# Spread weight products, own rows on ScalarE, and a second convolution added by transfers, in an eight-core transformer block

## What was changed

Seven things. (1) The weight products: `c1` pieces go through four staging buffers over the first eight unit beats (1, 1, 2, 2, 3, 3, 2, 2), `c2` pieces through two others, one a beat over sixteen beats. (2) In the quantizing chain VectorE's 64-wide multiply-and-max is replaced by a two-wide maximum reduction against a constant, its scaling product by a three-operand one that carries the factor, and ScalarE scales the 64 scales. (3) From row 9 on, ScalarE makes the normalised own row in `proj`, and GpSimd does so before. (4) `xn2` gets two more buffers from row 8 on. (5) The loads of ring 1 move from the last eight `proj` beats to unit beats 1 to 4. (6) In `conv2` the bias matmul goes; ScalarE copies the result out, and a transfer with addition puts it onto `d_oa`. (7) GpSimd adds the second convolution's bias to the loaded tile in `down`. The plan's costs of the beats change too.

```diff
 make_plan:
-            cd += 4.2 if a < T_own // 2 else 0.8
+            cd += 2.8 if a < T_own // 2 else 0.8
         elif kind == 'conv2':
-            cd += 5.6
-            cp += 5.0
+            cd += 6.9
+            cp += 5.6
 ...
-    for k in [2, 4] + [3] * 4 + [2] * 7:
+    for k in [1, 1, 2, 2, 3, 3, 2, 2]:
+        c1_loads[b - 1 if f else b - 3] = list(range(f, f + k))
+        c1_ops[b] = list(range(f, f + k))
 ...
+    for m in range(16):
+        c2_loads[first_beat['unit'] + m] = m
+        c2_ops[first_beat['unit'] + 1 + m] = m
+    xn2_buf = [t % 2 if t < 8 else t % 4 for t in range(T_own)]
 sync_program:
-                if a >= 8:
-                    ring_load(1, (a - 8,))
 ...
+            if kind == 'unit' and a[0] == 0 and 1 <= a[1] <= 4:
+                ring_load(1, (2 * a[1] - 2, 2 * a[1] - 1))
 scalar_program:
                 engine.activation(mag[sl][:], val[sl][:], AF.Abs, scale=P22
                                   ).then_inc(A_abs, 1)
+                engine.activation(scl[sl][:], scl[sl][:], AF.Copy, scale=SC6
+                                  ).then_inc(A_scl, 1)
 ...
+        def own_x(t):
+            ...
+            engine.activation(x1[t % 3][:], xo[xo_buf[t]][:], AF.Identity,
+                              bias=own_n[:, t:t + 1], scale=own_r[:, t:t + 1]
+                              ).then_inc(A_own, 1)
 ...
+        def conv2_out(t):
+            if t >= 2:
+                ac.wait_ge(L_ob[t % 2], 16 * (t // 2))
+            ...
+            for hh in range(2):
+                ac.wait_ge(P_c2, 2 * t + hh + 1)
+                engine.copy(oat[t % 2][:, hh * 512:(hh + 1) * 512], B[6 + hh][:]
+                            ).then_inc(A_oa, 1)
 vector_program:
-            engine.tensor_reduce(scl[sl][:].unsqueeze(2), blk(val[sl][:]), AX.X, ALU.max,
+            engine.tensor_reduce(tops[:, :, 0:1], blk(val[sl][:]), AX.X, ALU.max,
                                  apply_absolute_value=True).then_inc(V_max, 1)
             ve.wait_ge(V_max, it.q)
-            engine.tensor_scalar(scl[sl][:], scl[sl][:], SC6, 1e-12, ALU.mult, ALU.max
-                                 ).then_inc(V_scl, 1)
-            ve.wait_ge(V_scl, it.q)
-            engine.reciprocal(inv[sl][:], scl[sl][:]).then_inc(V_inv, 1)
+            engine.tensor_reduce(scl[sl][:].unsqueeze(2), tops[:], AX.X, ALU.max
+                                 ).then_inc(V_top, 1)
+            ve.wait_ge(V_top, it.q)
+            engine.reciprocal(iv[:], scl[sl][:]).then_inc(V_inv, 1)
             ve.wait_ge(V_inv, it.q)
-            engine.tensor_tensor(blk(val[sl][:]), blk(val[sl][:]),
-                                 inv[sl][:].unsqueeze(2).broadcast_to([128, 64, QB]),
-                                 ALU.mult).then_inc(V_u, 1)
+            engine.scalar_tensor_tensor(blk(val[sl][:]), blk(val[sl][:]), UP6,
+                                        iv[:].unsqueeze(2).broadcast_to([128, 64, QB]),
+                                        ALU.mult, ALU.mult).then_inc(V_u, 1)
 ...
-            elif kind == 'conv2':
-                for hh in range(2):
-                    ...
-                    ve.wait_ge(L_oat[a % 2], 16 * (a // 2 + 1))
-                    engine.tensor_tensor(oat[a % 2][:, cs], B[6 + hh][:], oat[a % 2][:, cs],
-                                         ALU.add).then_inc(V_oa, 1)
             elif kind == 'down':
                 ...
-                    ve.wait_ge(L_yo[a % 4], 16 * (a // 4 + 1))
+                    ve.wait_ge(G_yb, a + 1)
 gpsimd_program:
+        def conv2_add(t):
+            gp.wait_ge(A_oa, 2 * t + 2)
+            ...
+            engine.dma_start(d_oa[t * 128:(t + 1) * 128, :], oat[t % 2][:],
+                             accum_op=ALU.add).then_inc(L_ob[t % 2], 16)
 ...
+        def y_bias(t):
+            gp.wait_ge(L_yo[t % 4], 16 * (t // 4 + 1))
+            gp.wait_ge(L_c2w, 16)
+            engine.tensor_tensor(yo[t % 4][:], yo[t % 4][:], c2w[:], ALU.add).then_inc(G_yb, 1)
 tensor_program, conv2:
-                                      stop=False)
-                    engine.matmul(B[6 + hh][:], ones1[:], gc2b[:, hh * 512:(hh + 1) * 512],
-                                  start=False, stop=True).then_inc(P_c2, 1)
+                                           stop=m == 15)
+                    mm.then_inc(P_c2, 1)
```

More of the change, by code:

```diff
@@ L21 @@
 SC6 = (1.0 + 2.0 ** -22) / 6.0
+UP6 = 6.0 / (1.0 + 2.0 ** -22)
+LEAST = 6e-12
 P22 = 2.0 ** 22
@@ L26 @@
 NSLOT = 4
-SLOTB = 8704
+SLOTB = 8448
 OG0 = 12
@@ L409, in build_nc @@
     nall = lin('nall', [128, 16], F32)
+    tops = lin('tops', [128, 64, 2], F32)
+    inv = [lin(f'inv{i}', [128, 64], F32) for i in range(2)]
     kvbd = lin('kvbd', [128, 1024], BF16)
@@ L452, in build_nc @@
     zz = [at(f'zz{i}', [128, 512], F32, A0 + (140 + 2 * i) * KB) for i in range(2)]
-    xn2 = [at(f'xn2_{i}', [128, C], BF16, A0 + (144 + 2 * i) * KB) for i in range(2)]
+    xn2 = [at(f'xn2_{i}', [128, C], BF16, A0 + (144 + 2 * i if i < 2 else 132 + 2 * i) * KB)
+           for i in range(4)]
     x1 = [at(f'x1_{i}', [128, C], F32, A0 + (148 + 4 * i) * KB) for i in range(3)]
@@ L464, in build_nc @@
     oat = [at(f'oat{i}', [128, C], F32, A0 + (152 + 4 * i) * KB) for i in range(2)]
-    cst = [at(f'cst{i}', [128, C], F32, A0 + (136 + 4 * i) * KB) for i in range(6)]
+    cst = [at(f'cst{i}', [128, C], F32, A0 + o * KB)
+           for i, o in enumerate((140, 144, 136, 148, 152, 156))]
     quarter = [[4 * kc + u for kc in range(8)] for u in range(4)]
@@ L578, in x2T_load @@
         def x2T_load(g):
-            sp.wait_ge(L_xn2[0], 16 * (2 * g + 2))
-            sp.wait_ge(L_xn2[1], 16 * (2 * g + 2))
+            for t in range(4 * g, 4 * g + 4):
+                sp.wait_ge(L_xn2[xn2_buf[t]], xn2_use[t])
             if g:
@@ L610, in hqT_load, with c1_load @@
                                  transpose=True).then_inc(L_hT[g % 2], 16)
[L612 to L622, removed]
+        def c1_load(f):
+            k = f % 4
+            if f >= 4:
+                sp.wait_ge(A_c1, f - 3)
+            elif k == 0:
                 sp.wait_ge(V_oz, NQ)
-            elif k == 2:
-                sp.wait_ge(L_xn2[0], 16 * (T_own // 2))
-                sp.wait_ge(L_xn2[1], 16 * (T_own // 2))
+            elif k <= 2:
+                for m in range(2 * k - 2, 2 * k):
+                    sp.wait_ge(L_xn2[m], xn2_all[m])
             else:
@@ L688, in sync_program @@
                     x2T_load(a // 4 + 1)
-            for f in fold_loads.get(b, []):
-                cw_load(f)
+            for f in c1_loads.get(b, []):
+                c1_load(f)
+            if b in c2_loads:
+                c2_load(c2_loads[b])
+            if kind == 'unit' and a[0] == 0 and 1 <= a[1] <= 4:
+                ring_load(1, (2 * a[1] - 2, 2 * a[1] - 1))
             if kind == 'drain' and a == 0:
@@ L954, in scalar_program @@
                         ac.wait_ge(V_oz, NQ)
-                        ac.wait_ge(L_xn2[0], 16 * (T_own // 2))
-                        ac.wait_ge(L_xn2[1], 16 * (T_own // 2))
+                        for k in range(4):
+                            ac.wait_ge(L_xn2[k], xn2_all[k])
                         ac.wait_ge(G_xo, T_own)
[L958 to L962, removed]
+                        ac.wait_ge(A_c1, 16)
                     ac.wait_ge(L_const[2], 16)
@@ L974, in scalar_program @@
                                  ).then_inc(L_y[a % 4], 16)
-            for f in fold_ops.get(b, []):
-                if f < 16:
-                    c1_fold(f)
+            for f in c1_ops.get(b, []):
+                c1_fold(f)
             if b:
@@ L1059, in add_x1 @@
                 ve.wait_ge(P_pj, 2 * t + hh + 1)
-                ve.wait_ge(G_n, t + 1)
+                if t < 9:
+                    ve.wait_ge(G_n, t + 1)
+                else:
+                    ve.wait_ge(A_own, t - 8)
                 engine.tensor_tensor(x1[t % 3][:, cs], B[4 + hh][:], x1[t % 3][:, cs], ALU.add
@@ L1065, in scale_xn2 @@
             ve.wait_ge(A_r2, t + 1)
-            engine.tensor_scalar(xn2[t % 2][:], x1[t % 3][:], ssq[:, t:t + 1], None, ALU.mult
+            engine.tensor_scalar(xn2[xn2_buf[t]][:], x1[t % 3][:], ssq[:, t:t + 1], None, ALU.mult
                                  ).then_inc(V_xn2, 1)
@@ L1258, in gpsimd_program @@
         engine.memset(eps5[:], 1e-5).then_inc(G_init, 1)
+        engine.memset(tops[:], LEAST).then_inc(G_init, 1)
         engine.memset(kvbd[:], 0.0).then_inc(G_init, 1)
         engine.memset(ksbd[:], 0.0).then_inc(G_init, 1)
-        for v in vext[:2]:
-            engine.memset(v[:], 1.0).then_inc(G_init, 1)
+        engine.memset(vext[0][:], 1.0).then_inc(G_init, 1)
         gp.wait_ge(L_k[5], 16)
@@ L1272, in gpsimd_program @@
         gp.wait_ge(A_fold0, 4)
-        engine.memset(vext[2][:], 1.0).then_inc(G_init, 1)
+        for v in vext[1:]:
+            engine.memset(v[:], 1.0).then_inc(G_init, 1)
         for it in items[:NSLOT + 2]:
@@ L1281, in gpsimd_program @@
```

(21 more changed lines are left out.)

130 lines of the change are left out of this document (69 added, 61 removed).

## The program it belongs to

```python
xn = _layernorm(x)                                   # x: (2, 8192, 1024)
# attention block on xn
n1 = _rmsnorm(xn, scale1); q, k, v = split(n1 @ qkv_w.T)      # 16 heads of 64
q, k = exp(-0.5*q*q), exp(-0.5*k*k)
kv = einsum('bhnd,bhne->bhde', k, v)
z = 1/(einsum('bhnd,bhd->bhn', q, k.sum(2)) + 1e-6)
attn = einsum('bhnd,bhde,bhn->bhne', q, kv, z) @ proj_w.T + proj_b
x1 = xn + gamma*attn
xn2 = _rmsnorm(x1, scale2)
hdd = gelu(xn2 @ conv1_w.T + conv1_b)                # 2048 wide
a = x1 + gamma*(hdd @ conv2_w.T + conv2_b)
# feed-forward block on xn; Q = blockwise FP4 round trip, blocks of 16:
#   scale = max(max|block|/6, 1e-12); grid(|x/scale|)*sign*scale
h = silu(Q(xn) @ Q(w_gate).T) * (Q(xn) @ Q(w_up).T)  # 2816 wide
f = Q(h) @ Q(w_down).T
y = x + a + f
```

## Where the time went without the edit

| | |
|---|---|
| runs, us | 1443.42, 1450.87, 1454.32 (median 1450.87) |
| profiled execution, us | 1457.07; span of its slowest core 1455.4 |
| spans of the 8 cores, us | 1428.1 to 1455.4 |
| TensorE matmul busy | 1331.6 us, 91% |
| VectorE busy | 1041.5 us, 72% |
| ScalarE busy | 697.3 us, 48% |
| GpSimd busy | 522.2 us, 36% |
| granted TensorE clock, mean | 0.977 |
| DMA | 248.39 MB, mean 171 GB/s |

### Its profile

The page is one execution under the profiler, slowest core; times in us unless marked ns, Lnnn a source line. Parts: engine busy times, 40 slices in busy tenths (PEclk is TensorE's granted clock), DMA queues, the critical chain, the costliest instruction groups (busy, mean ns, idle before and its releaser), DMA issues.

```text
span 1455.4 us, 20574 instructions; the slowest of 8 cores (1428.1 to 1455.4 us)
## 1 busy us (share of the span) xinstructions
PE 1331.6 (91%) x6370; PEld 610.9 (42%) x6496; DVE 1041.5 (72%) x1256; ACT 697.3 (48%) x1025; POOL 522.2 (36%) x467
## 2 busy tenths in 40 slices
PE   2999999989999998988797979999999998999998
PEld 1444444444444443333342434444444465444444
DVE  4697897888999955987589998898889876011111
ACT  4677678667888767764362432254225421300000
POOL 3234343444332431668346653344244422000000
PEclk9999999999999999999899989999999999999999
DMA  9998879878543359879855527325442278995981
GB/s 290 278 220 216 232 223 224 245 241 247 159 136 102 116 165 179 189 209 229 225 209 137 160 78 173 106 91 130 105 136 75 73 151 166 177 187 124 180 174 73
DMA packets 281195, 248.39 MB, mean 171 GB/s; under 512 B 233200, under 2 KB 233216, under 8 KB 281088
## 3 DMA queue, kind: packets, MB, share of 16 engines
q1 hardware_dynamic: 242064, 113.85, 39.2%
q0 software_dynamic: 30960, 108.05, 23.5%
q10 hardware_dynamic: 8064, 25.17, 5.7%
HBM read 127.46 MB, written 64.49 MB: 132 GB/s over the span
## 4 chain that ended last, share of the span: by engine, by line
PE 43%; DVE 19%; DMA 14%; issue 13%; ACT 4%; SPq 3%; POOL 3%; DVEq 0%; ACTq 0%; POOLq 0%
PE ps L1470 14%; PE ps L1517 8%; PE ps L1499 7%; PE ps L1488 5%; DVE val L1042 5%; DMA val<-w_gate 4%; DVE scl L1027 4%; PE ps L1317 3%; DMA val<-w_up 3%; DMA xn2d<-xn 3%; PE ps L1350 2%; SPq L608 2%; DVE scl L1030 2%; DVE inv L1033 2%; POOL out L1194 2%
## 5 line engine op out<-in xcount | busy, mean ns | idle before, releaser
L1317 PE MATMUL ps<-w,xT 128*128 128x512 bf16 x1997 | 454.7, 381 | 29.7 <-ACT vext L791 10.0
L1194 POOL TENSOR_TENSOR out<-val,scl 128x1024 bf16<-128x1024 f32 x126 | 246.0, 1953 | 523.2 <-DVE val L1045 523.0
L1470 PE MATMUL ps<-rg,xqT 128*128 128x512 bf16 (+1 forms) x1512 | 317.9, 369 | 30.3 <-DVE val L1138 28.6
L1317 PEld LDWEIGHTS ps<-w,xT 128*128 128x128 bf16 x2048 | 196.7, 98 | 261.9 <-issue 43.3
L1470 PEld LDWEIGHTS ps<-rg,xqT 128*128 128x128 bf16 x1536 | 151.5, 100 | 192.2 <-issue 48.0
L1035 DVE TENSOR_TENSOR val<-val,inv 128x1024 f32<-128x1024 f32 x126 | 185.0, 1469 | 13.8 <-DVE inv L1033 0.9
L815 ACT ACTIVATE mag<-val 128x1024 f32<-128x1024 f32 x126 | 132.5, 1052 | 106.7 <-DVE val L1035 104.4
L1045 DVE SCALAR_TENSOR_TENSOR val<-mag,val 128x1024 f32<-128x1024 f32 x126 | 167.9, 1332 | 13.8 <-DVE val L1042 0.9
L1027 DVE TENSOR_REDUCE scl<-val 128x64 f32<-128x1024 f32 x126 | 152.0, 1206 | 31.3 <-DMA val<-w_gate 15.8
L1042 DVE SCALAR_TENSOR_TENSOR val<-mag,val 128x1024 f32<-128x1024 f32 x126 | 160.8, 1276 | 11.0 <-ACT mag L815 11.0
L1517 PE MATMUL ps<-wd,hqT 128*128 128x512 bf16 x689 | 153.2, 382 | 3.8 <-DMA hqT<-hqd 3.1
(11 more groups left out here) (92 smaller groups left out, 1209.2 us busy)
## 6 DMA issues: line engine op xcount, KB each, us to landing
xb<-x_all SPq DMA_DIRECT2D x64, 512.0 KB, 5.7
cst<-conv_wT SPq DMA_DIRECT2D x32, 512.0 KB, 5.7
val<-w_gate POOLq DMA_DIRECT2D x22, 512.0 KB, 6.5
val<-w_up POOLq DMA_DIRECT2D x22, 512.0 KB, 6.2
val<-w_down POOLq DMA_DIRECT2D x22, 512.0 KB, 5.4
hqd<-out POOLq DMA_DIRECT2D x44, 256.0 KB, 2.9
xo<-x_all SPq DMA_DIRECT2D x16, 512.0 KB, 5.8
oad<-xo POOLq DMA_DIRECT2D x16, 512.0 KB, 5.9
```

The source lines that it names most:

```text
L1194: engine.tensor_tensor(blk(out[sl][:]), blk(val[sl][:]), scl[sl][:].unsqueeze(2).broadcast_to([128, 64, QB]), ALU.mult).then_inc(G_out, 1)
L1317: mm = engine.matmul(bank[:], xt[:, kc, i * 128:(i + 1) * 128], wq_[part, kc][:, hh * 512:(hh + 1) * 512], start=kc == 0, stop=kc == 7)
L1470: mm = engine.matmul(bank[:, 0:w], xqT[kc][:, t * 128:(t + 1) * 128], ring[occ % 2][m][kc][:, 0:w], start=kc == 0, stop=kc == 7)
```

## Timing with the edit

The kernel now needs 3.7% less time.

The changed kernel takes 1393.58 us (median of 4 runs, 1390.12 to 1398.11), the kernel before 1447.46 us beside it: ratio 0.9625, 95% interval 0.957 to 0.968, 54 us less. The forecast was 1412 us with a range of 1388 to 1440 us. The profiled execution has a span of 1394.7 us on its slowest core.

What follows compares the result with a forecast made beforehand. The kernel was taken as bound by TensorE, other engines counting only where it idles or its clock sags, from projection to first convolution. 23 + 12 + 7 - 4 = 38 us off, about 1412 us, 8 in 10 between 1388 and 1440.

Steps and rivals of the forecast that it cites:

- The unit beats and the weight products: Projection to first convolution: one weight product per GpSimd beat, unit beat near 7 us, about 23 of 28.6 us back.
- VectorE's new operations: Projection to first convolution: replacements for scaling product (1,469 ns) and small operation (467 ns), shorter by 0.4 us together per item.
- The bias matmuls: Second convolution: 32 bias matmuls leave, each worth a pipelined slot of 0.22 us, not its 384 ns: 7 us.
- The projection: Projection: four xn2 buffers, own rows partly on ScalarE, ring loads moved out give back about 12 of 25.3 us.
- What was taken off: Ring loads compete with staged convolution weights in first unit beats; ScalarE gains small operations and 32 copies: 4 us off.
- The way to the other side: Second convolution: ScalarE waits for slow adding transfers, 14 beats at 4 us each, 1470 us; chance of slower 0.05.

## Afterwards

### Why the prediction was right on the side and short on the size

The kernel fell from 1447.46 to 1393.58 us, ratio 0.9625; 1412 us was forecast, from a sum of 38 us off the 1450.87 us measured before it, and 54 us came. The main cause is that VectorE is held up less by GpSimd: with the weight products bunched again and VectorE's small multiply-and-max back, the kernel took 1428.58 us, ratio 0.9877, which is 36 of the 54 us (ratios are to the kernel before on the same chip). Put back alone, each of three parts costs about the same ratio: the small operation (0.9758 with it back), the bunched weight products (0.9759) and the 32 bias matmuls of the second convolution (0.9758), each 0.013, or 19 us of 1447. The old projection costs 0.008, 12 us, with an interval (0.962 to 0.9794) that also holds no cost. The intervals reach 0.003 to 0.009 to either side and the costs sum to more than 54 us, so the last us are not to be added up. The stretches named below are times between the first matmuls of two stages, medians over cores 4 to 7 of one profiled execution of each kernel; a few us in them are noise.

**The unit beats and the weight products: the mechanism right for part of the wait, the place half right.** It was said that TensorE's 28.6 us of waits for VectorE's gate-times-up product lie between the projection and the first convolution and come from VectorE being stretched when GpSimd works off two or three products in a beat, and that spreading the products brings a unit beat near 7 us and gives back 23 us. The waits fell to 8.6 us, but 11.0 of the 28.6 us lay behind the start of the first convolution. With the products bunched again, on both ScalarE and GpSimd, the kernel took 1414.56 us; 4 us of its loss lie between the first unit and the first convolution and 11 us between there and the first matmul of the second convolution, and the waits came back only to 13.9 us, on a core where they were 28.6 us before and 8.6 after. The granted clock from the first unit to the first convolution (median of the eight cores) was 0.895 before, 0.965 after and 0.93 with the products bunched, so part of the gain there is clock. The part that belongs to the products shows in the timelines: the scaling product that takes 1.22 us alone took 5.58 us behind two of GpSimd's products and 3.24 us behind one, and ended 1.09 us after GpSimd in both. This agrees with the Trainium skill, "SBUF — State Buffer", section "Who interferes with whom": a VectorE instruction with two inputs in SBUF contends with a GpSimd instruction that reads SBUF, and the shared ports are an exclusive lock. A beat with one product takes 9.4 us, not near 7: one product still adds its 2.4 us. And 10.8 of the 28.6 us, on the core where they were read, come before GpSimd's first weight product. Of these, 8.6 us stand behind ScalarE, which waited 8.64 and 3.05 us for the stores of the last rows of xn2 and made the first gate value of the units only 17 us after TensorE's first unit matmul, against 4.1 to 4.4 us on all cores of the changed kernel. So a part of what was put down to the products is the projection's.

**VectorE's new operations: the step that failed.** It was said that other engines count only from the projection to the first convolution, and that VectorE's two new operations are shorter by 0.4 us together there; the 64 key and value beats and the convolution beats got nothing for them. The traces show the pair shorter by only 181 + 49 = 230 ns in the mean (467 to 286 and 1,469 to 1,420), the three-operand product hardly at all. But what counted is where the 181 ns sit. The multiply-and-max takes 195 ns alone and up to 3,095 ns beside GpSimd; the reduction takes 285 to 288 ns always. On one core of the kernel before, 33 of the 126 multiply-and-max operations took over 0.4 us, and each ended 0.04 to 0.07 us after an operation of GpSimd. The Trainium skill, "SBUF — State Buffer", section "Who interferes with whom", says that on trn2 `tensor_reduce` never contends with GpSimd while `tensor_scalar` can, and the durations agree. The three kernels that have the multiply-and-max back (one of them the whole old chain) and otherwise the changed code in the keys and values take 495.1 to 497.4 us there, the seven that have the reduction 484.9 to 492.9 us, means 496.0 and 488.9: about 7 us. Put back alone it costs 5 us more in the convolutions and 2 in the projection, most of the 18 us that the whole old chain costs in these stretches. In the keys and values TensorE waits for ScalarE and not for VectorE: the median over the cores of its waits for two of ScalarE's operations was 12.1 us before, 3.9 after and 10.6 with the small operation back, and ScalarE, which works in order, waited for VectorE's row statistics for 68, 30 and 55 us. A kernel with the same code there as the changed one waited 48 us, so this path is read from waits and not separated by a run. The wrong step was to read a mean of 467 ns as a cost of the operation, when its median is 196 ns and the rest is waiting, and to put the stages outside the middle of the kernel at nothing.

**The bias matmuls: right place, half the size.** Each was priced as one pipelined slot of 0.22 us, 7 us in all. With only the bias matmuls back the stretch from the first convolution to the last stage grew by 13.4 us, 0.42 us for each, and the starts in the timeline give 0.40 us: 3.86 us for sixteen matmuls and the bias against 3.46 us for sixteen. So a matmul with one row of weights between matmuls of 128 rows took nearly two slots. The Trainium skill, "TensorEngine Tiling (Array Packing)", section "Key Properties", says that a change of the tiling mode drains TensorE; the spacing here fits that, but no run changed the shape of the bias matmul to prove it. Taking VectorE out of the second convolution, with the loads that it needed, was worth a further 5 to 6 us (494.1 us with the whole old second convolution, 488.4 us with the bias matmuls alone), which the sum left out; these two were measured on different chips.

**The projection: 12 us forecast, 8 to 12 measured.** It was said that four buffers for xn2, own rows partly on ScalarE and the ring loads moved out give back 12 us. With the old projection back its own stretch was 8.3 us longer, and the ratio 0.9707. ScalarE's wait for the stores of xn2 was 25.3 us before, 1.9 after, and 27.3 with the old projection back.

**What was taken off: 4 us that didn't show.** It was feared that the ring loads compete with the loads of the convolution weights in the first unit beats, and that ScalarE has more to do. The stretch from the first unit to the first convolution was 74.2 us with the ring loads in it and 73.8 us without them. ScalarE's 126 small operations and 32 copies (243 and 581 ns each) were never taken out alone, so their cost is not known.

**The way to the other side didn't come up.** It was feared that the transfers that add to DRAM hold ScalarE up by 4 us in each second convolution beat. They are slower (7.6 us to landing against 5.1 us for the plain store), but ScalarE waited for them 1.3 us in all on the slowest core and 5.8 us at most on any, as there is more than one beat between the uses of a buffer. The last stage, with the bias now in it, took 159.7 us against 158.2 us before, within the noise of the experiments (157.0 to 164.0 us).

**Open:** 7 to 10 us between the first unit and the first convolution. The bunched products alone, with the small operation, or with the old projection gave 78 to 81 us there against 88.3 us before. By the trace they lie where ScalarE's first gate value of the units comes late, behind the stores of xn2: 14.7 to 23.0 us after the first unit matmul on the cores of the kernel before, but 6.4 to 10.9 us on fifteen of sixteen cores with the old projection back. What makes it so late wasn't found. Three parts together, and the plan of the jobs, which put two fewer of them into the projection, weren't tried.

### What to carry to other kernels

Read minimum, median and maximum of a VectorE operation before pricing it: where the mean lies far above the median, look at what ran on GpSimd when the long instances ended. Here a form that was never stretched was worth more than one with the shorter median, even in stages where TensorE doesn't wait for VectorE. When one engine's waits are summed up in a row, look at when each of them falls before giving them all one cause: here two of six came before the work that was blamed. Work for GpSimd that is handed out one piece a beat cost less here than the same work in twos and threes, though a single piece still added its length to the beat. A one-row matmul for a bias at the end of each accumulation cost nearly two full matmuls; move the bias to where an idle engine touches the tile anyway.

### What the runs showed of the hardware

- A multiply-and-max of 128x64 f32 on VectorE took 195 to 3,095 ns, and each of 33 instances over 0.4 us ended 0.04 to 0.07 us after an operation of GpSimd; a maximum reduction of 128x128 to 128x64 took 285 to 288 ns in the same place.
- A two-operand and a three-operand product of 128x1024 f32 on VectorE took the same 1.22 us alone, and both stretched beside GpSimd (to 8.16 us in the kernel before and 5.14 us in the changed one at most).
- A matmul of one row of weights between matmuls of 128 rows cost 0.40 to 0.42 us instead of 0.216 us.
- A transfer of 512 KB that adds to DRAM landed 7.6 us after its issue, a plain one from the same tiles 5.1 us (medians on the slowest core; 6.9 to 8.0 and 5.0 to 6.3 us over the cores).
